# Marking and counting the ties of all rows in the check pass of a top-p search

**Trace summary.** One profiled execution on the slowest core, in us unless ns is written; L12 is line 12 of the kernel. 1 busy time (PEld: TensorE's weight loads), 2 busy tenths in 40 slices (PEclk: granted clock), 3 DMA queues, 4 the chain that ended last, 5 costly groups with the idle time before them and its releaser, 6 DMA issues.

```text
span 777.7 us, 8552 instructions
## 1 busy us (share of the span) xinstructions
PE 679.9 (87%) x2865; PEld 454.0 (58%) x2865; DVE 547.0 (70%) x1302; ACT 397.9 (51%) x631; POOL 67.8 (9%) x73
## 2 busy tenths in 40 slices
PE   2999999999996698998899799999994088798897
PEld 2755764578863447995554344444441077576797
DVE  6423337944454888742899989979999967888762
ACT  4382138901333834442889979870003677686300
POOL 0300000002023000000000000000001733220000
PEclk9999999999998999999999999999997579899999
DMA  8500000001000000000000100000002000000001
GB/s 320 184 13 0 1 27 1 0 4 38 28 29 3 0 1 2 1 2 1 1 0 0 48 0 0 1 0 0 2 0 85 1 1 1 0 1 0 1 24 51
DMA packets 13980, 16.98 MB, mean 22 GB/s; under 512 B 3962, under 2 KB 12578, under 8 KB 13932
## 3 DMA queue, kind: packets, MB, share of 16 engines
q1 hardware_dynamic: 13244, 16.00, 6.0%
q10 hardware_dynamic: 688, 0.39, 0.2%
HBM read 13.62 MB, written 2.77 MB: 21 GB/s over the span
## 4 chain that ended last, share of the span: by engine, by line
PE 59%; DVE 27%; ACT 7%; issue 3%; POOL 2%; DMA 1%; DVEq 0%; ACTq 0%; SPq 0%; POOLq 0%
PE ps L490 46%; PE ps L856 4%; DVE cand L1580 3%; DVE xres L1691 2%; PE ps L702 2%; DVE probs L1384 2%; PE ps L528 2%; PE ps L863 2%; DVE cand L1374 2%; POOL probs L478 2%; DVE gT L1591 2%; DVE xres L1575 1%; DVE xres L1413 1%; DVE xres L1757 1%; PE ps L616 1%
## 5 line engine op out<-in xcount | busy, mean ns | idle before, releaser
L1413 DVE SCALAR_TENSOR_TENSOR xres<-probs,stat 128x1354 f32<-128x1354 f32 x72 | 114.2, 1650 | 0.0
L490 PE MATMUL ps<-wide,adjT 128*128 128x512 f32 (+3 forms) x242 | 106.4, 595 | 0.0
L490 PE MATMUL ps<-adjT,h 128*128 128x512 f32 (+3 forms) x264 | 103.0, 549 | 1.8 <-DVE probs L1384 1.8
L490 PEld LDWEIGHTS ps<-wide,adjT 128*128 128x128 f32 (+3 forms) x242 | 45.5, 188 | 59.8 <-issue 59.8
L490 PEld LDWEIGHTS ps<-adjT,h 128*128 128x128 f32 (+1 forms) x264 | 50.3, 193 | 50.5 <-issue 41.4
L1041 ACT ACTIVATE waste<-probs,stat 128x1354 bf16<-128x1354 f32 (+1 forms) x38 | 54.1, 1425 | 15.9 <-DVE stat L1409 14.8
L490 PE MATMUL ps<-h,gT 128*128 128x257 f32 (+3 forms) x242 | 57.8, 396 | 0.0
L702 PE MATMUL ps<-ident,probs 128*128 128x128 f32 (+2 forms) x220 | 31.3, 298 | 25.5 <-POOL probs L478 24.4
L490 PE MATMUL ps<-wide,probs 128*128 128x257 f32 (+3 forms) x242 | 53.4, 380 | 0.0
L490 PEld LDWEIGHTS ps<-h,gT 128*128 128x128 f32 (+3 forms) x242 | 46.8, 197 | 8.1
L1043 ACT ACTIVATE waste<-waste 128x1354 bf16<-128x1354 bf16 (+1 forms) x38 | 50.6, 1333 | 1.2
(11 more groups left out here) (269 smaller groups left out, 1254.7 us busy)
## 6 DMA issues: line engine op xcount, KB each, us to landing
probs<-in_adj SPq DMA_DIRECT2D x10, 677.0 KB, 14.4
wb<-in_L_gnn_U SPq DMA_DIRECT2D x6, 256.0 KB, 3.0
x_rows<-xres SPq DMA_DIRECT2D x10, 128.0 KB
wide<-x_rows SPq DMA_DIRECT2D x1, 1280.0 KB
out_rows<-xres SPq DMA_DIRECT2D x10, 128.0 KB
xres<-in_x SPq DMA_DIRECT2D x2, 512.0 KB, 5.7
probs<-in_adj SPq DMA_DIRECT2D x1, 391.4 KB
wb<-in_L_gnn_weight ACTq DMA_DIRECT2D x1, 256.0 KB, 4.8
```

Of the source, the lines that this page charges most:

```text
L490: last = pe.matmul(dst, lhsT, rhs, start=(k == 0), stop=(k == len(pairs) - 1))
L1413: V.scalar_tensor_tensor(dumps[t % 2], probs[:, t, :], limit[:, t:t + 1], probs[:, t, :], ALU.is_ge, ALU.mult, accum_out=S["mass"][:, t:t ...
```

**Old kernel.**

| what | value |
|---|---|
| median of three runs | 779.17 us |
| the profiled execution, and its span | 779.45 us, 777.7 us |
| busy PE, VectorE, ScalarE, GpSimd | 87%, 70%, 51%, 9% of the span |
| chain that ended last | PE 59%, VectorE 27%, ScalarE 7%, GpSimd 2% |
| one row sum above a limit on VectorE (L1413) | 1650 ns |
| one pass of a tie mark on ScalarE (L1058, L1059) | 1425 ns |
| one beta add on GpSimd (L472) | 1274 ns |
| from 596 to 619 us: VectorE, ScalarE, PE busy | 21.81, 19.54, 1.12 of 23 us |
| from 619 to 629 us: PE busy, granted clock | 4.79 of 10 us, 0.50 |

**Reference program.**

```python
def _adj_from_feats(Xa, W1, W2, W3):
    logits = (Xa @ W1) @ W2 @ (Xa @ W3).T / TAU
    idx = jnp.argsort(-logits, axis=1)
    csum = jnp.cumsum(jax.nn.softmax(jnp.take_along_axis(logits, idx, axis=1), axis=1), axis=1)
    k_i = jnp.sum(csum < 0.9, axis=1) + 1          # so many of the largest stay
    ...
    return jax.nn.softmax(jnp.where(keep, logits, -jnp.inf), axis=1)
for s in range(2):
    A = _adj_from_feats(Xa, W1, W2, W3)
    Xf = Rf @ Xf; Xb = Rb @ Xb; Xa = A @ Xa
    Z = Z + (Xf @ U1[s] + Xb @ U2[s] + Xa @ U3[s])
Y = X + Z
x = x + (Y - mean(Y)) / sqrt(var(Y) + eps) * gamma + beta
```

**Patch.** The check pass itself now makes the ties' marks and keeps them: VectorE marks rows 0 to 5 by equality and ScalarE rows 6 to 10, each counting them, in eleven separate buffers (freed parts of `hT`, `wide`, `cand` and others). The mass at the threshold is worked out from the count and from the mass above it. Under the branch, row 0 is compared and row 1 scanned; row 0's product goes to a place of its own, so that the branch can redo it. Beta is added to x2 by GpSimd at the end of layer 1, into y, and that is written to memory; it is read back once row 0 is turned. TensorE waits for U3 after the first product of the walk back instead of before it.

```diff
-SHARED = (4, 4, 3, 3, 4, 4, 4, 4, 4, 4)
+SHARED = (4, 4, 3, 3, 4, 4, 4, 4, 4)
+MARKED = 6
...
+        first_row = wide[:, 0:N]
+        second_order = wide[:, N:N + N // 2].bitcast(BF16)
+        spans = [(hT[:].rearrange("p c n -> p (c n)").bitcast(BF16), k) for k in range(4)] + [
+            (wide[:, NT * D:2 * NT * D].bitcast(BF16), k) for k in range(4)]
+        marks = [waste, scratch[:, N:N + N // 2].bitcast(BF16),
+                 cand[:].rearrange("p t n -> p (t n)").bitcast(BF16)[:, 0:N]] + [
+            region[:, k * N:(k + 1) * N] for region, k in spans]
...
             for t in range(NT):
-                sp.wait_ge(x2_ready, t + 1)
-                sp.dma_start(x2_dram[t * P:t * P + rows(t), :], xres[0:rows(t), t, :]).then_inc(x2_out, 16)
+                sp.wait_ge(x2_biased, t + 1)
+                sp.dma_start(x2_dram[t * P:t * P + rows(t), :], y[0:rows(t), t, :]).then_inc(x2_out, 16)
...
             sp.wait_ge(sfb_made, NT)
+            sp.wait_ge(p_turned, 3 * NT + 3)
+            sp.wait_ge(compared, 2)
             sp.wait_ge(x2_out, 16 * NT)
...
+            pool.wait_ge(beta_in, 16)
+            for t in range(NT):
+                r = rows(t)
+                pool.wait_ge(x2_ready, t + 1)
+                ch.tell(nc.gpsimd.tensor_tensor(y[0:r, t, :], xres[0:r, t, :], rowv[0:r, 2, :], ALU.add), x2_biased)
+
             pool.wait_ge(xa_made, NT)
...
-            pool.wait_ge(x2_in, 32)
-            pool.wait_ge(vec_in, 48)
-            for t in range(NT):
-                r = rows(t)
-                ch.tell(nc.gpsimd.tensor_tensor(x3[0:r, t, :], x3[0:r, t, :], rowv[0:r, 1, :], ALU.add),
-                        x2_biased)
...
-            pe.wait_ge(u3_in, 32)
             for t in range(NT):
                 walk_back(t)
+                if t == 0:
+                    pe.wait_ge(u3_in, 32)
                 attended_before(t)
...
-            def mark_others(t):
-
-                r = rows(t)
-                buf = other[t % 2][0:r, :]
-                if t == 0:
-                    act.wait_ge(threshold_ready, 1)
-                if t >= 2:
-                    act.wait_ge(compared, t - 1)
-                ch.link(nc.scalar.activation(buf, probs[0:r, t, :], ACT.Abs, bias=S["tneg"][0:r, t:t + 1]))
-                ch.tell(nc.scalar.activation(buf, buf, ACT.Relu, bias=cols[0:r, 11:12], scale=-1.0), other_ready)
+            def mark_ties():
+
+                act.wait_ge(threshold_ready, 1)
+                for t in range(MARKED, NT):
+                    r = rows(t)
+                    buf = marks[t][0:r, :]
+                    ch.link(nc.scalar.activation(buf, probs[0:r, t, :], ACT.Abs, bias=S["tneg"][0:r, t:t + 1]))
+                    ins = nc.scalar.activation(buf, buf, ACT.Relu, bias=cols[0:r, 11:12], scale=-1.0,
+                                               accum_out=S["scount"][0:r, t:t + 1])
...
+            act.wait_ge(x2_out, 16 * NT)
             take_neighbours(range(SX_EARLY))
...
-            share_mass(probes)
-            mark_others(0)
-            mark_others(1)
+            mark_ties()
...
-            dve.wait_ge(x2_out, 16 * NT)
+            dve.wait_ge(x2_biased, NT)
...
+            def mark_equal(t):
+
+                r = rows(t)
+                return V.scalar_tensor_tensor(marks[t][0:r, :], probs[0:r, t, :], S["tstar"][0:r, t:t + 1],
+                                              tiny[0:r, :].broadcast_to([r, N]), ALU.is_equal, ALU.mult,
+                                              accum_out=S["scount"][0:r, t:t + 1])
...
+            def first_rows():
+
+                compare(0).then_inc(compared, 1)
+                tie_ranks(1).then_inc(early_scan, 1)
 
             def settle_search():
 
-                recheck(ch, 1 + len(SEARCH))
+                ch.tell(V.tensor_scalar(S["tneg"], S["tstar"], -1.0, None, ALU.mult), threshold_ready)
                 ch.link(V.memset(unit, 1.0))
-                with dve.If(any_row(ch, S["open"], meanwhile=scan_early) > 0):
+                ch.link(V.memset(tiny, TINY))
+                for t in range(MARKED):
+                    if t == 3:
+                        dve.wait_ge(xu_made, NT)
+                    (ch.link if t == MARKED - 1 else ch.lag)(mark_equal(t))
+                ch.link(tie_ranks(0))
+                add_back(NT - 1)
+                dve.wait_ge(others_marked, 1)
+                ch.link(V.tensor_tensor(S["f1"], S["scount"], S["tstar"], ALU.mult))
+                ch.link(V.scalar_tensor_tensor(S["mass"], S["f1"], 1.0 / TINY, S["above"], ALU.mult, ALU.add))
+                ch.link(V.tensor_tensor(S["missed"], S["mass"], S["goal"], ALU.is_lt))
+                ch.link(V.tensor_tensor(S["open"], S["open"], S["missed"], ALU.mult))
+                with dve.If(any_row(ch, S["open"], meanwhile=first_rows) > 0):
...
-            for k in range(NT):
-                if k > 0:
+            for k in range(1, NT):
+                if k > 1:
                     scan_ties(k)
                 if k >= 3:
                     add_attended(k - 3)
                 if k == 7:
-                    dve.wait_ge(vec_in, 48)
-                    dve.wait_ge(x2_biased, NT)
+                    dve.wait_ge(vec_in, 32)
+                    dve.wait_ge(x2_in, 32)
```

More of the change, by code:

```diff
@@ L38 @@
 BACK_AT = {5: (0, 1), 6: (2,), 7: (3, 4), 8: (5,)}
-ADD_AT = {6: (0, 1), 7: (2,), 8: (3,), 9: (10,)}
+ADD_AT = {6: (0, 1), 7: (2,), 8: (3,)}
 ADD_IN_WINDOW = {0: 4, 3: 5, 6: 6, 9: 7}
-SHARED = (4, 4, 3, 3, 4, 4, 4, 4, 4, 4)
+SHARED = (4, 4, 3, 3, 4, 4, 4, 4, 4)
+MARKED = 6
 BELOW = 1.0 - 2.0 ** -24
@@ L130, in gnn_stack @@
         w1T = gT[0:A, N:N + C * P].rearrange("p (c n) -> p c n", c=C)
-        other = (waste, scratch[:, N:N + N // 2].bitcast(BF16))
         order = scratch[:, N + N // 2:2 * N].bitcast(BF16)
+        first_row = wide[:, 0:N]
[5 more added lines that the diff above has]
+            region[:, k * N:(k + 1) * N] for region, k in spans]
         left = gT[:, 0:N]
@@ L190, in gnn_stack @@
         vec_in = sem("vec_in")
+        beta_in = sem("beta_in")
         x2_out = sem("x2_out")
@@ L258, in gnn_stack @@
         threshold_ready = sem("threshold_ready")
-        other_ready = sem("other_ready")
+        others_marked = sem("others_marked")
+        settled = sem("settled")
         p_turned = sem("p_turned")
@@ L398, in _ @@
             sp.dma_start(rowv[:, 1, :], bcast(b_gcnb)).then_inc(l1_in, 16)
+            sp.dma_start(rowv[:, 2, :], bcast(beta)).then_inc(beta_in, 16)
             sp.dma_start(cols[:, 8:9], bcast(ba)).then_inc(l1_in, 16)
@@ L420, in _ @@
             sp.wait_ge(x2_ready, NT)
-            for k, v in enumerate((gamma, beta, b_l3)):
+            for k, v in enumerate((gamma, b_l3)):
                 sp.dma_start(rowv[:, k, :], bcast(v)).then_inc(vec_in, 16)
@@ L477, in _ @@
                 pool.wait_ge(compared, t + 1)
-                ch.tell(nc.gpsimd.tensor_tensor(probs[0:r, t, :], masked[0:r, :], probs[0:r, t, :], ALU.mult),
-                        product_ready)
+                kept = probs[0:r, t, :] if t else first_row
+                ch.tell(nc.gpsimd.tensor_tensor(kept, masked[0:r, :], probs[0:r, t, :], ALU.mult), product_ready)
         @block.tensor
@@ L695, in turn_weights @@
                 pe.wait_ge(*((product_ready, t + 1) if step else (masked_ready, t + 1)))
+                if step and t == 0:
+                    pe.wait_ge(settled, 1)
                 for g, group in enumerate(GROUPS):
@@ L700, in turn_weights @@
                     for q, jt in enumerate(group):
-                        row = hT[0:r, t, :] if step == 0 and t < 2 else probs[0:r, t, :]
+                        row = hT[0:r, t, :] if step == 0 and t < 2 else first_row if t == 0 else probs[0:r, t, :]
                         last = pe.transpose(bank(job % (5 - step), rows(jt), r, q * P),
@@ L1048, in share_mass @@
                         ch.tell(ins, share_ready)
-            def mark_others(t):
-                r = rows(t)
-                buf = other[t % 2][0:r, :]
-                if t == 0:
-                    act.wait_ge(threshold_ready, 1)
-                if t >= 2:
-                    act.wait_ge(compared, t - 1)
-                ch.link(nc.scalar.activation(buf, probs[0:r, t, :], ACT.Abs, bias=S["tneg"][0:r, t:t + 1]))
-                ch.tell(nc.scalar.activation(buf, buf, ACT.Relu, bias=cols[0:r, 11:12], scale=-1.0), other_ready)
+            def mark_ties():
[6 more added lines that the diff above has]
+                                               accum_out=S["scount"][0:r, t:t + 1])
+                    if t < NT - 1:
+                        ch.link(ins)
+                    else:
+                        ch.tell(ins, others_marked)
             def split_adj(t):
@@ L1160, in _ @@
             turned_weights(1, 0)
-            mark_others(2)
             for t in range(1, NT):
                 turned_weights(1, t)
-                if t < NT - 2:
-                    mark_others(t + 2)
```

(41 more changed lines are left out.)

**Forecast.** The prediction took TensorE to set most of the row loop and VectorE rows 7 and 8. Savings of 3 (U3 wait), 3.8 (check pass) and 5 us (row loop) sum to 11.8, so 767.4 us, range 761 to 773.

**Outcome.** Run time went down by 2.3%.

The kernel with the change takes 762.47 us (median of four runs, 760.04 to 763.31) beside 779.5 us before (778.98 to 781.29). The ratio is 0.9772, with a 95% interval of 0.9745 to 0.98. The profiled execution took 762.43 us with a span of 760.6 us, 17.1 us less than before.

The account below looks back on a forecast made before the run.

Parts of the forecast that it names:

- the loop: Row loop: scans stop waiting 12.9 us for ScalarE's marks; TensorE's waits for GpSimd shrink from 13 to about 8, giving 5 us.
- the wait for U3: Step 1's walk-back: its first product needs no U3, only ScalarE's last evictions (1 us), so about 3 of 3.6 us go.
- the stretch ahead of it: From the start to TensorE's products with U1 and U2 of step 1: forecast difference 0 us.
- The check pass: From 596.3 us to GpSimd's first product: 22.9 us before, some 19.1 after with marks made there, so 3.8 us earlier.
- part of the scans' wait: Row loop: not all 12.9 us counts, since VectorE needs TensorE's product three rows later, behind a turn and product (1.85 plus 4.84 us).
- rows 7 and 8: Late rows of the row loop: VectorE, with the layer-3 inputs, sets their pace instead of TensorE.
- TensorE's own row: Row loop: TensorE needs 6.5 to 6.7 us per row against VectorE's 6.1, so it sets rows 3 to 6.
- The way to be slower: Beta adds (11 x 1.27 us) precede GpSimd's splitting of h; if TensorE's first weighted sums wait, 14 us more: 781 us; slower 0.04.

**Why the prediction was right in direction and partly wrong in its terms.**

**The main cause.** 7.75 of the 17.1 us come from the row loop, because the tie scans no longer wait for marks that ScalarE made inside it. With ScalarE doing the same marks in the loop again, unused, the changed kernel took 761.82 us; with the scans made to wait for them, 769.52 us. The 7.7 us between the two are the price of the wait. Both runs keep the earlier start of the loop and the early comparison and scan, so these do not make the gain. ScalarE's 26 us of freed time bring little by themselves: with the unused marks the loop took 80.6 us instead of 79.8, and the time was no higher (762.47 us without them).

**The sum was 11.8 us, and the kernel gained 17.1 between the two profiles.** The time lies inside the range that was stated, but three terms were too small or missing: the loop (5 forecast, 7.75 measured), the wait for U3 (3 and 4.7), and the stretch ahead of it (0 and 1.2). The check pass was a little too large (3.8 and 3.4).

**The row loop was forecast at 5 us, and it was 7.75.** The step that failed is the way of counting. The forecast took TensorE as the pace and counted only how far its waits for GpSimd's products would shrink, from 13 us to 8. These waits shrank by less, from 24.4 - 11.3 = 13.1 us to 9.4, so 3.7 us. What the count left at nothing was the rest of TensorE's time: its wait for the last row's product, which VectorE makes (1.1 us before, none after), and its own work, which became shorter, from 70.25 to 67.13 us busy. VectorE is the engine to count by, since its work is the same before and after (69.61 and 69.51 us). Its scans waited 12.9 + 1.1 = 14.0 us for marks, and after the change not at all; in exchange it waits 6.7 us in the loop for TensorE's products of three rows ago, where it had no such wait. That leaves 7.3 us; another 0.5 us are shorter gaps between its instructions, for which the profile names no wait, and together they are the measured 7.8. The forecast was right that part of the scans' wait would come back as a wait for TensorE, and that rows 7 and 8 would be VectorE's, where TensorE waits 3.12 and 3.83 us. It put TensorE's own row at 6.5 to 6.7 us, with a turn of 1.85 us, which lies between the two lengths of turns in the profile before (1.4 us, and 2.3 to 2.6 at a lower granted clock); after the change the turns of rows 2 to 6 came 6.0 to 6.6 us apart.

**TensorE's shorter work is not the main cause.** Before the change, the turn and the product after some gaps took 2.3 to 2.6 and 5.8 to 6.3 us instead of 1.4 and 4.95, and after it fewer did. But in the changed kernel with unused marks TensorE was busy for 69.54 us of the loop, nearly as long as before, and the loop still took 80.6 us, 7.0 us less than before. Filling the gaps ahead of two slow rows in the kernel before with unused transposes brought these rows back to 1.36 and 4.95 us, and the time stayed (777.13 us, ratio 0.9995, 0.9981 to 1.0009); as other rows became slow in the profile of that run, it does not show what the slower work costs.

**The wait for U3 was forecast at 3 us; it was 4.7 between the two traces.** The size of the wait itself came out right partly by luck. The forecast took the load's 3.6 us for the wait, took 1 us off for the evictions and rounded up; the wait was 4.16 us (438.94 to 443.10), the gap that stayed is 1.11 us (437.71 to 438.82), and the difference is 3.05. What was left out is that the product behind the longer gap took 13.1 us and behind the shorter one 11.4. The granted clock was 0.50 (1.2 GHz) from 444 to 447 us in the profile before, inside that product, and 1.00 (2.4 GHz) over the whole product after. The move of this wait alone, in the kernel before, gave 774.76 us (ratio 0.9956, 0.9939 to 0.9972) and the product in 11.4 us; filling the gap with unused transposes, with the wait kept, gave the product in 11.2 us and 776.65 us (ratio 0.9982, 0.9966 to 0.9997). So the gap of 4.2 us cost 1.7 us more than its own length in the profile before, and keeping TensorE busy in it gained 0.2 to 2.6 us. It is not so in every execution: in the profile of the kernel before with transposes in the row loop the unfilled wait was 3.68 us, and the product took 11.4 us. The Trainium skill, "TensorE: Matmul & The Clock Gate", Part 1, says that TensorE's clock is throttled by default and that activity releases the throttle; the filled gap agrees (1.00 granted in it and over the product after it).

**The check pass was forecast at 3.8 us; it was 3.4.** That is from its first instruction to GpSimd's first product of a row, 23.09 us before and 19.68 after; the forecast began the pass before 0.17 us late, at the first sum. The forecast had VectorE and ScalarE end together. ScalarE's five marked rows took 15.0 us (590.48 to 605.47) and not 14.3, mostly since reading out the accumulator lengthens a counted row (the second pass is 1.52 with it, not 1.43), and VectorE then waited 1.5 us for them. This part of the change was not run by itself.

**The way to be slower did not come.** The beta adds ahead of GpSimd's splitting of h were priced at up to 14 us. At the end of layer 1 they took 0.72 us each, not 1.27, and most of them lay between GpSimd's waits for the tiles of x2. The splitting began 3.8 us later than before (231.92 and 228.10 us) and was done by 245.3 us; TensorE's first product with it started at 297.4 us. So nothing waited for those adds.

**1.2 us are unexplained.** The changed kernel is that much ahead at the products with U1 and U2 (418.57 and 419.80 us). Of this 0.9 us are there at 217.5 us, in the attention of layer 1. Three executions whose code was the kernel before's up to there stood 2.4, 2.8 and 3.1 us ahead of the profile before at the products with U1 and U2, so this is within what executions differ by.

**What to carry to other kernels.**

When a change takes waits out of a ring of engines, each of which waits for another, count by the engine whose work stays the same: its idle time before, less the waits that will take their place. An engine can set the pace by the order of its program, without being the busiest: a row's mark stood behind ScalarE's copies of the turned row two before it. Taking that wait away paid 7.7 us, while ScalarE's freed 26 us paid 0.8 us in the loop and nothing in the median. A wait of TensorE can cost more than its length: here, in one of two executions, the wait for U3 also made the product behind it 1.7 us longer.

**What the runs showed of the hardware that was not expected.**

After a gap of 4.2 us TensorE's next product was 1.7 us longer (13.1 and 11.4 us); after a gap of 3.68 us in another execution, and with 24 unused transposes in the gap, it was not. The length of one gap does not tell by itself: in the changed kernel the turn after 3.12 us took 1.42 us as usual and the turn after 3.83 us took 2.61, while with the unused marks added a gap of 3.12 us was followed by a turn of 2.61 us. The two turns in the changed kernel's timeline:

```profile
659.35 1.42 PE L715 MATMUL ps<-ident,probs 128*128 128x128 f32 x11 [3.12 <-POOL probs L490]
...
669.39 2.61 PE L715 MATMUL ps<-ident,probs 128*128 128x128 f32 x11 [3.83 <-POOL probs L490]
671.79 6.39 PE L501 MATMUL ps<-h,gT 128*128 128x257 f32 x22
```

In the check pass before, VectorE's row sums became longer while GpSimd added beta, and GpSimd's adds did too. The timelines of VectorE and GpSimd before:

```profile
599.32 1.62 DVE L1413 SCALAR_TENSOR_TENSOR xres<-probs,stat 128x1354 f32<-128x1354 f32 x1
600.87 2.08 DVE L1413 SCALAR_TENSOR_TENSOR xres<-probs,stat 128x1354 f32<-128x1354 f32 x1
```

```profile
599.61 14.80 POOL L472 TENSOR_TENSOR wide<-wide,rowv 128x256 f32<-128x256 f32 x11 [357.92 <-DMA wide<-x_rows]
```

Three sums took 1.62 us and the four behind them 2.08, 1.8 us more in all. The adds took between 0.72 and 1.93 us each there, and 0.72 us each where the changed kernel makes them, at the end of layer 1. After the change, with GpSimd idle in the check pass, six marks of the same length took 1.62 us each, but they also read only one of their inputs from SBUF (the other is `tiny`, in PSUM). The Trainium skill, "SBUF — State Buffer", "SBUF: two separate sides", says that VectorE with two inputs in SBUF and GpSimd reading SBUF compete for one pair of ports; the longer sums, which read the probabilities twice, and the longer adds agree. What this part of the move is worth by itself was not tried.
